# Layer norm ahead of the turned weights, and the copies of x held back, at the start of a selective-scan kernel

## The chip, the cores and the metric

The kernel runs on one core of a Trainium2 chip. Its time is the device time in microseconds (us), the median of several runs. Five engines with queues of their own take part: TensorE (PE, whose weight loads are listed as PEld), VectorE (DVE), ScalarE (ACT), GpSimd (POOL) and SyncE (SP), which here only issues transfers (DMAs). They wait for each other through semaphores.

## The reference

x is 8 batches of 256 channels by 1024 tokens. Twelve layers are applied one after the other, each to all batches. What one layer computes, cut to its core:

```python
xn = (x - mu) / jnp.sqrt(var + LN_EPS) * ln_g + ln_b
xp = jnp.einsum('bld,ed->ble', xn, pw) + pb
z = jax.nn.silu(xp)
xf = jax.nn.softplus(jnp.einsum('bld,ed->ble', xp, cfw) + cfb)
x1 = _ssm(xf, dbcw, dtpw, dtpb, alog, dp)
xr = xp[:, ::-1, :]
xb = jax.nn.softplus(jnp.einsum('bld,ed->ble', xr, cbw) + cbb)
x2 = _ssm(xb, dbcw, dtpw, dtpb, alog, dp)[:, ::-1, :]
return x1 * z + x2 * z + skip
# in _ssm, with 16 states n for each channel d:
#   h = exp(delta * A) * h + delta * B * x,   y = sum over n of C * h,  result y + x * D
```

## The kernel before, in words

Channels lie on the 128 partitions (two groups of them), tokens in the free dimension. One batch of one layer is an item, `it`; there are 96. For each item the scan is cut in 64 tiles (2 channel groups by 2 directions by 16 states), each 128 by 1024: ACT makes exp(delta * A) (line 500), PE spreads a row of B over the partitions (656), DVE multiplies (791) and scans (807), POOL multiplies by the row of C (352), and PE adds the tiles up (666). Beside the tiles of one item, the next item is prepared: layer norm, projection, two "conv" products with softplus, the small products that give delta, B and C. In which tile slot each step of the preparation stands is written down by hand in the `..._AT` tables.

Only the first item has nothing to stand beside. Its preparation is written by `run_layers` (236), which every engine calls with its own pieces, so it gives the order of each engine's queue. Before, that order was:

- `load_raw(0)`: ACT issues 13 small transfers with the first layer's weights: the square matrix of the projection (436), the rows for B, C and delta (447 to 449), A (451) and seven vectors (453). The vectors go one value to a partition.
- `weights(part, 0, 0)` for six parts: PE turns the matrices (transposes through `ident`, 634) in `bank0` and `bank1` of PSUM, and ACT copies them out (465). `raw_w` holds one square matrix at a time, so when the first is turned, ACT issues the load of the second (436), and after that one the third. Then the bias product (641), `pbias` (481) and the scaling of the projection's weights by the layer norm's gain (485).
- `prepare(k, 0, 0)` for k from 0 to 63. Layer norm comes first: two halves (h0 and h1, 512 tokens each) of mean on PE (684; the same line serves all products over channels), subtraction on DVE (821), square on ACT (520), variance on PE (684), Ln and Exp on ACT (599, 601), product on POOL (368). Then comes the projection, PE 684 `w,wt`, and its way out, ACT 526; and then the rest of the preparation.
- `begin()`, and the first tile slots.

SP issues the load of the first batch into `pre` (294), then eight transfers of 1 MB that copy x into the output (314; each item's result is later added to the output in place), and then the load of the second batch, for which it waits on `delta_ready`. POOL waits for all eight copies (`primed`, 347) before its first product of the preparation.

The mean and the variance use `bank0` and `bank1`, and so do the turned weights. All of it writes the same two banks of PSUM.

Of the kernel before, what the change touches and what calls it, by code (L numbers as in the profile page):

```python
# [17 lines left out]
def conv_seq_kernel(nc, x, ln_g, ln_b, proj_w, proj_b, convf_w, convf_b, convb_w, convb_b,  # L18
                    dbc_w, dtp_w, dtp_b, A_log, D_param, out):
    LAYERS, D = ln_g.shape  # L20
    NB, _, HH, WW = x.shape
    T = HH * WW
    DT = D // P
    NH = T // HALF
# [5 lines left out]
    TILES = GROUPS * DT  # L30
# [15 lines left out]
    FIRST = 6  # L46
# [8 lines left out]
    VAR_AT, RSTD_AT, NORM_AT = (9, 11), (11, 15), (9, 16)  # L55
    PROJ_AT, XP_AT = (15, 15, 19, 19), (16, 16, 19, 19)
# [14 lines left out]
    AHEAD = 3  # L71
    N_VEC = 7
    G_, B_, PB_, CFB_, CBB_, DTB_, DP_ = range(N_VEC)
    RAW_DMAS = 4 + 1 + 1 + N_VEC
# [4 lines left out]
    with ExitStack() as ctx:  # L79
# [3 lines left out]
        def sem(name):  # L83
            return ctx.enter_context(nc.semaphore(name))
# [64 lines left out]
        raw_loaded = sem("raw_loaded")  # L149
        square_loaded = sem("square_loaded")  # L150
# [14 lines left out]
        logvar = sem("logvar")  # L165
# [23 lines left out]
        primed = sem("primed")  # L189
# [35 lines left out]
        def early(it, n):  # L225

            return isinstance(it, int) and it < n
# [5 lines left out]

        def run_layers(weights, slots, prepare, begin, tail, load_raw, e, first=FIRST):
            def no_weights(part):
                pass

            def turn(it, b, s, more, next_weights=no_weights):  # L240

                slots(it, s, first, TILES, more > 0, next_weights)
                if more:
                    slots(it + 1, 1 - s, 0, first, more > 1, no_weights, b)
                else:
                    tail(it, s, b)

            load_raw(0)
            for part in range(PARTS):
                weights(part, 0, 0)  # L250
            for k in range(TILES):
                prepare(k, 0, 0)
            begin()
            slots(0, 0, 0, first, True, no_weights)
            with e.Fori(0, LAYERS - 1) as layer:
                load_raw(layer + 1)
                with e.Fori(0, NB // 2 - 1) as pair:
                    it = layer * NB + pair * 2
                    turn(it, pair * 2, 0, 2)
                    turn(it + 1, pair * 2 + 1, 1, 2)  # L260
                it = layer * NB + (NB - 2)
                turn(it, NB - 2, 0, 2, lambda part: weights(part, layer + 1, it + 2))
                turn(it + 1, NB - 1, 1, 2)
            last = (LAYERS - 1) * NB
            with e.Fori(0, NB // 2 - 1) as pair:
                it = pair * 2 + last
                turn(it, pair * 2, 0, 2)
                turn(it + 1, pair * 2 + 1, 1, 2)
            turn(last + NB - 2, NB - 2, 0, 1)
            turn(last + NB - 1, NB - 1, 1, 0)  # L270
# [5 lines left out]
        @block.sync  # L276
        def _(sp):
            def load_c(it, k, s):

                sp.wait_ge(p_ready, tiles(it, k + 1 - NC))  # L280
                d, n = (k // NS) % DIRS, k % NS
                sp.dma_start(c_sb[k % NC][:], c_rows[s, d, NS + n:NS + n + 1, :].to_broadcast([P, T])
                             ).then_inc(c_loaded[k % NC], 16)

            def load_b(it, k, s):
                d, n, i = (k // NS) % DIRS, k % NS, SHARED.index(k)
                sp.wait_ge(h_ready, tiles(it, max((SHARED[i - 1] + 1) if i else (SHARED[-1] + 1 - TILES), -SEED)))
                sp.dma_start(v_sb[:], c_rows[s, d, n:n + 1, :].to_broadcast([P, T])).then_inc(vb_loaded, 16)

            def load_x(n, src, b):  # L290

                if not early(n, 1):
                    sp.wait_ge(delta_ready, (n - 1) * 2 + 1)
                sp.dma_start(pre[:], src[b]).then_inc(x_loaded, 16)

            def step(it, b, src, ahead=True):
                s = b % 2
                sp.wait_ge(c_stored, it * 32 + 32)
                for k in range(TILES):
                    if k + B_AHEAD in SHARED:  # L300
                        load_b(it, k + B_AHEAD, s)
                    load_c(it, k, s)
                    if k == LOADX_AT and ahead:
                        if b < NB - 2:
                            if src is out_d:
                                sp.wait_ge(stored, (it + 3 - NB) * 16)
                            load_x(it + 2, src, b + 2)
                        else:
                            sp.wait_ge(stored, (it + 3 - NB) * 16)
                            load_x(it + 2, out_d, b + 2 - NB)  # L310

            load_x(0, x_d, 0)
            for b in range(NB):
                sp.dma_start(out_d[b], x_d[b]).then_inc(primed, 16)
            load_x(1, x_d, 1)
            for b in range(NB):
                step(b, b, x_d)
            with sp.Fori(1, LAYERS - 1) as layer:
                for b in range(NB):
                    step(layer * NB + b, b, out_d)  # L320
            last = (LAYERS - 1) * NB
            for b in range(NB):
                step(last + b, b, out_d, b < NB - 2)
            sp.wait_ge(stored, 16 * (last + NB))
# [3 lines left out]
        def _(pool):  # L328
# [15 lines left out]
            pool.wait_ge(consts_clear, 5)  # L344
            pool.sem_inc(consts_ready, 1)
            pool.sem_inc(p_ready, SEED)
            pool.wait_ge(primed, 16 * NB)

            def product(it, k, s):
                pool.wait_ge(h_ready, tiles(it, k + 1))  # L350
# [69 lines left out]
            def tail(it, s, b):  # L420
                pool.wait_ge(gated, it * DT + DT)
                nc.gpsimd.memset(v_sb[:, 0:1], 0.0)
                finish(it, s, b)

            run_layers(nothing, slots, prepare, nothing, tail, nothing, pool)


        @block.scalar
        def _(act):
# [177 lines left out]
                    if more:  # L607
                        prepare(k - AHEAD, it + 1, 1 - s)

            run_layers(weights, slots, prepare, nothing, nothing, load_raw, act, FIRST + AHEAD)  # L610


        @block.tensor
        def _(pe):
# [3 lines left out]
            def weights(part, layer, n):  # L618
                for j in range(4):
                    if part != PE_TURNS[j]:  # L620
                        continue
                    if j == 0:
                        pe.wait_ge(raw_loaded, (layer + 1) * (16 * RAW_DMAS))
                        pe.wait_ge(dtp_out, n * (2 * FILLS))
                    if j > 1:
                        pe.wait_ge(turned_out, layer * 4 + (j - 1))
                    if j != 1:
                        pe.wait_ge(square_loaded, layer * 48 + (0, 0, 1, 2)[j] * 16 + 16)
                    for q in range(4):
                        if j != 1:  # L630
                            src = raw_w[:, q % DT, (q // DT) * P:(q // DT + 1) * P]
                        else:
                            src = raw_dbc[:, q * P:(q + 1) * P] if q < DT else raw_dtp[:, q - DT, :]
                        mm = pe.transpose(bank[j % 2][:, q * P:(q + 1) * P], src, ident[:])
                    mm.then_inc(turned, 1)
# [135 lines left out]
            def begin():  # L771
                rep_b(0, 0, 0)
                rep_b(0, 1, 0)
# [2 lines left out]
                for k in range(TILES - LAG, TILES):  # L776
                    add_up(it, k)

            run_layers(weights, slots, prepare, begin, tail, nothing, pe)


        @block.vector
# [88 lines left out]
```

## Time and profile before

| | us |
|---|---|
| median of 3 runs | 21142.09 |
| lowest and highest | 21125.18, 21143.07 |
| profiled execution, own time | 21148.16 |
| its span, first to last instruction | 21146.5 |

The profile is of one execution, 6 us above the median. Its page gives busy times over the whole span; the change lies in the first 140 us of it, so the rows that matter come from views of that stretch: the chain of waits (each step followed back to what released it), the instructions in order of time, the transfers with their times to landing, and windows with the busy times and the granted clock of TensorE (1.00 is its higher level of 2.4 GHz, 0.50 the lower of 1.2 GHz).

### The profile page before, as it was taken

The page shows a single profiled execution, that of the slowest core. Times are in us where ns is not written, and L with a number is a line of the kernel's source. Part 1 is how long each engine was busy: PE and PEld are TensorE (multiplying, and loading weights), DVE is VectorE, ACT ScalarE, POOL GpSimd, SP SyncE. Part 2 cuts the span into 40 slices and gives each one's busy share as a digit, 9 for nine tenths or more (in the row PEclk, how much of TensorE's full clock was granted, in tenths as well). Part 3 has the DMA queues.
Part 4 walks back from the last instruction along what each step waited for, and adds up shares of the span by engine and source line. Part 5 has one row for each costly group of instructions (what it writes and reads, how often), then busy time and mean ns, then how long its engine had stood idle before and what let it go on. Part 6 is the DMA issues. An engine that isn't in the chain of part 4 may idle for free.

```text
span 21146.5 us, 192534 instructions
## 1 busy us (share of the span) xinstructions
PE 18486.7 (87%) x46368; PEld 7537.6 (36%) x46368; DVE 20040.8 (95%) x11904; ACT 11624.6 (55%) x12409; POOL 19961.2 (94%) x8174
## 2 busy tenths in 40 slices
PE   7888888888888888888888888888888888888888
PEld 3333333333333333333333333333333333333333
DVE  7999999999999999999999999999999999999999
ACT  5555555555555555555555555555555555555554
POOL 7999999999999999999999999999999999999998
PEclk9999999999999999999999999999999999999999
DMA  4555555555555555555555555555555555555555
GB/s 160 183 186 183 186 185 183 187 183 190 180 186 185 185 185 181 189 183 181 189 181 185 184 184 185 185 187 180 187 185 184 184 184 187 182 185 185 186 185 176
DMA packets 1101818, 3886.20 MB, mean 184 GB/s; under 512 B 147584, under 2 KB 158336, under 8 KB 1100416
## 3 DMA queue, kind: packets, MB, share of 16 engines
q1 hardware_dynamic: 1023616, 3733.38, 50.2%
q0 software_dynamic: 26112, 100.67, 2.6%
q10 hardware_dynamic: 50688, 36.88, 0.7%
q8 instruction: 463, 7.59, 0.1%
q14 instruction: 939, 7.69, 0.1%
HBM read 3744.62 MB, written 134.22 MB: 183 GB/s over the span
## 4 chain that ended last, share of the span: by engine, by line
issue 35%; POOL 20%; DVE 19%; PE 17%; DMA 4%; ACT 4%; DVEq 1%; ACTq 1%; POOLq 0%; SPq 0%
DVE ring L807 12%; POOL ring L352 11%; PE y L666 10%; DVE bv L791 5%; DMA c<-c_rows 4%; PE bv L656 3%; POOL delta L392 3%; PE bank L684 3%; ACT dA L500 2%; POOL parts L382 1%; POOL v L360 1%; DVE w L821 1%; POOL u L400 1%; PE bank L731 1%; POOL dbc L377 1%
## 5 line engine op out<-in xcount | busy, mean ns | idle before, releaser
L352 POOL TENSOR_TENSOR ring<-ring,c 128x1024 f32<-128x1024 f32 x6144 | 14326.7, 2372 | 218.9 <-DVE ring L807 214.5
L666 PE MATMUL y<-ring,ident 128*128 128x512 f32 x24576 | 11788.8, 607 | 621.3 <-POOL ring L352 527.8
L807 DVE TENSOR_TENSOR_SCAN ring<-dA,bv 128x1024 f32<-128x1024 f32 x5376 | 12024.4, 2272 | 100.3
L500 ACT ACTIVATE dA<-delta,a_step 128x1024 f32<-128x1024 f32 x5376 | 6022.4, 1146 | 2835.7 <-DVE ring L807 2241.8
L791 DVE TENSOR_TENSOR bv<-u,bv 128x1024 f32<-128x1024 f32 x5376 | 6333.3, 1214 | 842.5 <-POOL u L400 396.1
L666 PEld LDWEIGHTS y<-ring,ident 128*128 128x128 f32 x24576 | 4756.5, 195 | 4961.0 <-issue 3524.0
L656 PE MATMUL bv<-parts,select 128*128 128x512 bf16 x10752 | 3303.5, 389 | 1853.9 <-DVE ring L807 1836.9
L656 PEld LDWEIGHTS bv<-parts,select 128*128 128x128 bf16 x10752 | 729.9, 99 | 5758.4 <-DVE ring L807 5152.3
L500 ACT ACTIVATE bv<-delta,a_step 128x1024 f32<-128x1024 f32 x768 | 859.5, 1119 | 2441.7 <-DVE ring L807 2325.2
L360 POOL TENSOR_TENSOR v<-u,v 128x1024 f32<-128x1024 f32 x768 | 1812.3, 2360 | 128.8 <-DMA v<-c_rows 127.7
L807 DVE TENSOR_TENSOR_SCAN ring<-bv,v 128x1024 f32<-128x1024 f32 x768 | 1739.3, 2265 | 31.0 <-ACT bv L500 31.0
L684 PE MATMUL bank<-z,wt 128*128 128x512 f32 x3072 | 1442.5, 592 | 0.8 <-ACT z L526 0.8
L368 POOL TENSOR_TENSOR w<-w,tmp 128x1024 f32<-128x1024 f32 x192 | 453.4, 2362 | 776.1 <-ACT tmp L601 776.1
L504 ACT ACTIVATE tmp<-bank,vec 128x512 f32<-128x512 f32 x768 | 525.5, 684 | 1154.0 <-PE bank L684 927.4
L504 ACT ACTIVATE pre<-bank,vec 128x512 f32<-128x512 f32 x768 | 527.4, 687 | 924.5 <-PE bank L684 571.8
L731 PE MATMUL bank<-dbc,wt_dbc 128*128 128x512 f32 x1536 | 775.1, 606 | 119.8 <-ACT delta L505 114.3
L684 PEld LDWEIGHTS bank<-z,wt 128*128 128x128 f32 x3072 | 583.5, 190 | 735.9 <-issue 731.9
L684 PE MATMUL bank<-pre,mean_w 128*128 128x512 f32 x1536 | 734.2, 601 | 2.0 <-ACT wt L485 1.3
L684 PE MATMUL bank<-w,wt 128*128 128x512 f32 x1536 | 690.4, 592 | 1.7 <-POOL w L368 1.7
L520 ACT ACTIVATE pre<-w 128x1024 f32<-128x1024 f32 x192 | 202.9, 1057 | 772.7 <-DVE w L821 772.7
L552 ACT COPY dbc<-bank 128x512 f32<-128x512 f32 x384 | 220.2, 574 | 636.5 <-POOL parts L382 397.2
L526 ACT ACTIVATE z<-bank,pbias 128x512 f32<-128x512 f32 x384 | 251.6, 680 | 522.2 <-PE bank L684 522.2
(65 smaller groups left out, 10688.8 us busy)
## 6 DMA issues: line engine op xcount, KB each, us to landing
c<-c_rows SPq DMA_DIRECT2D x6144, 512.0 KB, 4.4
v<-c_rows SPq DMA_DIRECT2D x768, 512.0 KB, 4.9
out_dram<-z POOLq DMA_DIRECT2D x96, 1024.0 KB, 11.9
pre<-out_dram SPq DMA_DIRECT2D x88, 1024.0 KB, 5.2
c_rows<-dbc ACTq DMA_DIRECT2D x192, 128.0 KB, 1.9
pre<-in_x_dram SPq DMA_DIRECT2D x8, 1024.0 KB, 5.1
out_dram<-in_x_dram SPq DMA_DIRECT2D x8, 1024.0 KB, 18.2
raw_w<-in_L_conv_proj_w_dram ACTq DMA_DIRECT2D x12, 256.0 KB, 5.6
```

The source lines that it names most:

```text
L352: nc.gpsimd.tensor_tensor(ring[k % NR][:], ring[k % NR][:], c_sb[k % NC][:], ALU.mult).then_inc(p_ready, 1)
L360: nc.gpsimd.tensor_tensor(v_sb[:], u_of(d, s)[:, c, :], v_sb[:], ALU.mult).then_inc(vp_ready, 1)
L368: nc.gpsimd.tensor_tensor(wh, wh, tmp[:, 0:1, half(h)].to_broadcast([P, DT, HALF]), ALU.mult).then_inc(normed, 1)
L392: nc.gpsimd.tensor_tensor(delta_of(d, s)[:], delta_of(d, s)[:], scratch[j][:], ALU.add).then_inc(delta_ready, 1)
L500: nc.scalar.activation(to[:], delta_of(d, s)[:, c, :], ACT.Exp, scale=a_step[s][:, c, n:n + 1]).then_inc(da_ready, 1)
L504: nc.scalar.activation(scratch[j][:, e, half(h)], bank[i % 2][:], ACT.Abs, bias=bias).then_inc(abs_done, 1)
L656: mm = pe.matmul(bv[k % 2][:, half(h)], select[:, n:n + 1].to_broadcast([P, P]), parts_of(d, s)[:, half(h)], start=True, stop=True)
L666: mm = pe.matmul(y[:, half(h)], ident[:], ring[k % NR][:, half(h)], start=(k % HALF_TILES == 0), stop=(k % HALF_TILES == HALF_TILES - 1), ...
L684: mm = pe.matmul(dst[:], lhs(c), rhs[:, c, half(h)], start=(c == 0), stop=(c == DT - 1))
L731: pe.matmul(bank[i % 2][:], wt_dbc[:, DT + e, :], dbc[:, half(h)], start=True, stop=True).then_inc(dtp_ready, 1)
L791: nc.vector.tensor_tensor(bv[k % 2][:], u_of(d, s)[:, c, :], bv[k % 2][:], ALU.mult).then_inc(v_ready, 1)
L807: nc.vector.tensor_tensor_scan(h, a, b, 0.0, ALU.mult, ALU.add).then_inc(h_ready, 1)
```

## The change

`run_layers` gets an argument `alone`: that many steps k of the first item's preparation are placed ahead of the six parts of `weights`, the rest behind. PE passes min(PROJ_AT) = 15, ACT passes RSTD_AT[1] + 1 = 16: on both, exactly the layer norm. SP waits for the first layer's weights (`raw_loaded`, and all three square matrices in `square_loaded`) before it issues the copies of x into the output. PE's first turn of layer 0 waits until ACT has read both variances out of the banks (`logvar`). POOL's wait for the copies moves from ahead of its preparation to `begin`, ahead of its first tile.

```diff
-        def run_layers(weights, slots, prepare, begin, tail, load_raw, e, first=FIRST):
+        def run_layers(weights, slots, prepare, begin, tail, load_raw, e, first=FIRST, alone=0):
...
             load_raw(0)
+
+            for k in range(alone):
+                prepare(k, 0, 0)
             for part in range(PARTS):
                 weights(part, 0, 0)
-            for k in range(TILES):
+            for k in range(alone, TILES):
                 prepare(k, 0, 0)
             begin()
...
             load_x(0, x_d, 0)
+            sp.wait_ge(raw_loaded, 16 * RAW_DMAS)
+            sp.wait_ge(square_loaded, 48)
             for b in range(NB):
                 sp.dma_start(out_d[b], x_d[b]).then_inc(primed, 16)
             load_x(1, x_d, 1)
...
             pool.sem_inc(p_ready, SEED)
-            pool.wait_ge(primed, 16 * NB)
...
-            run_layers(nothing, slots, prepare, nothing, tail, nothing, pool)
+            def begin():
+                pool.wait_ge(primed, 16 * NB)
+
+            run_layers(nothing, slots, prepare, begin, tail, nothing, pool)
...
-            run_layers(weights, slots, prepare, nothing, nothing, load_raw, act, FIRST + AHEAD)
+            assert RSTD_AT[1] < min(XP_AT)
+            run_layers(weights, slots, prepare, nothing, nothing, load_raw, act, FIRST + AHEAD, RSTD_AT[1] + 1)
...
                         pe.wait_ge(dtp_out, n * (2 * FILLS))
+                        if early(layer, 1):
+                            pe.wait_ge(logvar, NH)
...
-            run_layers(weights, slots, prepare, begin, tail, nothing, pe)
+            assert max(VAR_AT) < min(PROJ_AT)
+            run_layers(weights, slots, prepare, begin, tail, nothing, pe, alone=min(PROJ_AT))
```

PE's queue at the start of the program, before: the turns of the weights (634), the bias product (641), the mean and the variance (684 with `pre`), and then the projection (684 with `w,wt`). `x_loaded` is the landing of the first batch, `raw_loaded` and `square_loaded` those of the weights.

```order
L634 MATMUL bank<-ident,raw_w 128x128 [waits dtp_out,square_loaded,raw_loaded,consts_ready]
L634 MATMUL bank<-ident,raw_w 128x128 x3
L634 MATMUL bank<-ident,raw_dbc 128x128 x2
L634 MATMUL bank<-ident,raw_dtp 128x128 x2
L634 MATMUL bank<-ident,raw_w 128x128 [waits square_loaded,turned_out]
...
L641 MATMUL bank<-vec,wt 128x1 [waits vec_copied,turned_out]
L641 MATMUL bank<-vec,wt 128x1 x3
L684 MATMUL bank<-pre,mean_w 128x512 [waits x_loaded,bias_ready,dtp_out,scaled,turned_out]
...
L684 MATMUL bank<-w,wt 128x512 [waits logvar,normed]
```

The same queue now, with the new line numbers (644 is the old 634, 651 the old 641, 694 the old 684):

```order
L694 MATMUL bank<-pre,mean_w 128x512 [waits dtp_out,x_loaded,consts_ready]
L694 MATMUL bank<-pre,mean_w 128x512
...
L694 MATMUL bank<-pre,mean_w 128x512 [waits centred,squared]
L694 MATMUL bank<-pre,mean_w 128x512
L644 MATMUL bank<-ident,raw_w 128x128 [waits logvar,square_loaded,dtp_out,raw_loaded]
L644 MATMUL bank<-ident,raw_w 128x128 x3
L644 MATMUL bank<-ident,raw_dbc 128x128 x2
L644 MATMUL bank<-ident,raw_dtp 128x128 x2
...
L651 MATMUL bank<-vec,wt 128x1 x3
L694 MATMUL bank<-w,wt 128x512 [waits normed,bias_ready,logvar,scaled,turned_out]
```

The eight products of the layer norm have moved ahead of everything that needs weights, and the projection now stands right behind the bias product.

ACT's queue behind its 13 weight transfers, now (527 is the old 520, the square; 606 and 608 the old 599 and 601; 477 to 492 the handling of the weights, 443 the load of the next square matrix):

```order
L460 DMA raw_vec<-in_L_conv_D_param_dram 128x2x1
L527 ACTIVATE pre<-w 128x2x512 [waits centred] x2
L606 ACTIVATE tmp<-bank,eps 128x512 [waits delta_ready,var_ready]
L608 ACTIVATE tmp<-tmp 128x512 [waits logvar]
L606 ACTIVATE tmp<-bank,eps 128x512 [waits delta_ready,var_ready]
L608 ACTIVATE tmp<-tmp 128x512 [waits logvar]
L477 ACTIVATE a_cur<-raw_a 128x32 [waits a_ready,raw_loaded]
L480 COPY vec<-raw_vec 128x14 [waits diag_ready,dtp_out]
L443 DMA raw_w<-in_L_conv_convf_w_dram 128x2x256 [waits turned]
L472 COPY wt<-bank 128x512
```

The six instructions of the layer norm, which stood behind the scaling of the weights (485), now stand between the last weight transfer and the first use of what those transfers bring. From the first tile on, the rows of all engines are the same as before.

## Rows read from the trace of the kernel before

**Rows 1.** The page: span, busy times, and the shares of the chain.

```profile
span 21146.5 us, 192534 instructions
PE 18486.7 (87%) x46368; PEld 7537.6 (36%) x46368; DVE 20040.8 (95%) x11904; ACT 11624.6 (55%) x12409; POOL 19961.2 (94%) x8174
DVE ring L807 12%; POOL ring L352 11%; PE y L666 10%; DVE bv L791 5%; DMA c<-c_rows 4%; PE bv L656 3%; POOL delta L392 3%; PE bank L684 3%; ACT dA L500 2%; POOL parts L382 1%; POOL v L360 1%; DVE w L821 1%; POOL u L400 1%; PE bank L731 1%; POOL dbc L377 1%
```

**Rows 2.** Chain of waits, first 48 us: start us, us, what.

```profile
7.42 0.53 ACTq L453
7.97 2.16 ACTq L453
...
23.28 12.88 DMA raw_vec<-in_L_conv_D_param_dram
...
36.25 1.10 PE bank L634 x4
...
37.37 2.62 DMA raw_w<-in_L_conv_convf_w_dram
...
41.25 2.74 DMA raw_w<-in_L_conv_convb_w_dram
...
45.22 1.51 PE bank L641 x8
```

**Rows 3.** Transfers of the first 60 us: KB each, median us to landing.

```profile
out_dram<-in_x_dram SPq DMA_DIRECT2D x8, 1024.0 KB, 18.2
pre<-in_x_dram SPq DMA_DIRECT2D x1, 1024.0 KB, 4.9
...
raw_vec<-in_L_conv_D_param_dram ACTq DMA_DIRECT2D x1, 1.0 KB, 12.9
```

**Rows 4.** Chain of waits from 48 us.

```profile
48.05 6.70 PE bank L684 x8
...
60.86 7.15 PE bank L684 x16
```

**Rows 5.** Single instructions in order of time: start us, us, what [idle before].

```profile
0.87 0.43 SPq L294 DMA_DIRECT2D pre<-in_x_dram  x1
...
23.28 3.63 ACTq L453 DMA_DIRECT2D raw_vec<-in_L_conv_D_param_dram  x1
...
53.10 1.06 ACT L520 ACTIVATE pre<-w 128x1024 f32<-128x1024 f32 x1 [5.14 <-DVE w L821]
...
59.16 0.69 ACT L599 ACTIVATE tmp<-bank,eps 128x512 f32<-128x512 f32 x1 [0.84 <-PE bank L684]
...
113.76 0.39 SPq L294 DMA_DIRECT2D pre<-in_x_dram  x1
...
137.63 4.67 POOL L352 TENSOR_TENSOR ring<-ring,c 128x1024 f32<-128x1024 f32 x2 [4.66 <-DVE ring L807]
```

**Rows 6.** The second layer's weight transfers: last issue, and its landing (140 to 180 us).

```profile
158.40 0.57 ACTq L453 DMA_DIRECT2D raw_vec<-in_L_conv_D_param_dram  x1
```

```profile
raw_vec<-in_L_conv_D_param_dram ACTq DMA_DIRECT2D x1, 1.0 KB, 2.8
```

**Rows 7.** Stretches: busy us of PE, PEld, DVE, ACT, POOL, clock, DMA share, GB/s.

```profile
48.00:52.00 4.00, 3.95 (x5) 1.83 (x6) 0.16 (x1) 0.00 (x0) 0.00 (x0) 1.00 0.00 0
104.00:110.00 6.00, 2.80 (x8) 0.96 (x6) 0.00 (x0) 5.54 (x6) 4.16 (x3) 1.00 0.00 0
110.00:116.00 6.00, 4.16 (x8) 1.26 (x8) 0.00 (x0) 5.84 (x11) 5.92 (x2) 1.00 0.28 62
...
119.00:122.00 3.00, 0.00 (x0) 0.00 (x0) 0.00 (x0) 2.73 (x2) 1.61 (x2) 0.50 0.98 366
```

**Rows 8.** The same four turns in the running kernel, in order of time.

```profile
1634.17 0.60 PE L634 MATMUL bank<-ident,raw_w 128*128 128x128 f32 x4
```

**Rows 9.** The copies of x: issue times min/median/max, then landing.

```profile
L314 SPq DMA_DIRECT2D out_dram<-in_x_dram x8: 602/648/2509, 1.4 to 8.1; - x8
...
DMA to landing us min/median/max: 7.4/18.2/27.4
```

## The prediction

> **What bounds the kernel now.** I read the page first. DVE is busy for 95% of the span and POOL for 94% [rows 1], but the diff touches only the first item's preparation, so the whole-span shares say little about it. They do say one thing: from the first tile on the engines chase each other through semaphores, nothing there waits for a fixed moment, and the rows of every engine from that point on are unchanged. A microsecond taken out of the way to the first tile therefore comes off the end, one for one. The question is how many are on that way.
>
> For that I read the chain of waits over the first 48 us [rows 2]. It runs through ACT's 13 weight transfers. The first eight leave ACT's queue by 7.42 + 0.53 = 7.95 us, about half a microsecond each. The ninth takes 2.16 us to issue, and the last is issued only at 23.28 us and lands 12.88 us later. So the first turn on PE starts at 36.25 us. Next I looked for what else moved data then: the eight copies of x, 1 MB each, issued from 1.4 us on [rows 9] and landing a median 18.2 us after issue [rows 3]. The last one, issued at 8.1 us, lands at most 27.4 us later, at 35.5 us [rows 9]. The same 1 KB transfer for the second layer, with only the c rows for company, takes 0.57 us to issue and 2.8 us to land [rows 6], against 12.9 us here [rows 3]. The copies are what holds the weights up.
>
> Behind the first turn the chain has two stretches. The weights: 36.25 us to the first mean at 48.05 us, 11.80 us, of which 2.62 and 2.74 us are waits for the second and third square matrix [rows 2, 4]. The layer norm: 48.05 to the first projection at 60.86 us, 12.81 us [rows 4]. ACT's second Ln, the one that frees `bank1`, ends at 59.16 + 0.69 = 59.85 us, 11.80 us after the first mean [rows 5]. (The two 11.80 are a coincidence.)
>
> The layer norm needs only x. x was issued at 0.87 us and landed 4.9 us later, at 5.8 us [rows 3, 5]: it then lay there for 42 us.
>
> **The change, part by part.**
>
> Copies held back. The first eight issues already run at about half a microsecond each beside the copies. Five more at up to 0.57 us [rows 6] end at 7.95 + 5 × 0.5 = 10.5 us, the last issued at about 9.9 us, and with 2.8 us to land the weights are there at 12.7 us instead of 36.2 us. Bounds: the first batch of x still travels until 5.8 us, so the landing can't be read off exactly; from 12 us to (if the issues stay as slow as before) 36 us. I take 12.7, since the row that resembles it most, [rows 6], is as small as the transfer is.
>
> Layer norm first. PE starts the mean at 5.8 us. DVE and ACT follow with the distances of before: the first square started 5.05 us after the first mean (53.10 − 48.05) [rows 4, 5], so ACT is wanted at 10.9 us, and its queue is through with the issues at about 10.5 us. That is a margin of only 0.4 us; every microsecond by which the issues end later goes straight onto the path. The second Ln ends at 5.8 + 11.8 = 17.6 us. The weights landed at 12.7 us, so the later of the two is the layer norm, and the new wait on `logvar` is the one that ends last: PE's first turn starts at 17.6 us. The two small ACT instructions that handle A and the vectors stand behind the second Exp, and finish while PE turns. POOL's second product ends some 3 us after the second Ln and is hidden under the turns.
>
> Weights, unchanged in length: 17.6 + 11.8 = 29.4 us for the first projection, against 60.86 us. That is 31.5 us off the path.
>
> POOL's wait. It no longer stands ahead of the layer norm's product. The copies are issued once the third square matrix has landed: before, at 41.25 + 2.74 = 43.99 us, now 18.65 us earlier, at 25.3 us. They took 35.5 − 1.4 = 34.1 us in company of the weights, so they land by 59.4 us. POOL's first tile product, behind which the wait now stands, started at 137.63 us before [rows 5] and comes at about 108 us. The cover is 49 us, cost nothing. Between 25 and 59 us no other transfer of the kernel is on the way. Behind the copies on SP's queue stands the load of the second batch, which waits for `delta_ready`, and went out at 113.76 us before [rows 5], about 84 us now. If the copies were that late, SP's first c rows would be late too; they would need more than twice their time.
>
> TensorE's clock is the one term that is neither. In 48 to 54 us the passes of the mean go at the lower level's pace: eight take 6.70 us, 0.84 us each, and the projection's sixteen take 7.15 us, 0.45 us each [rows 4]. (The clock column says 1.00 at 48 to 52 us [rows 7]; there is no change recorded before that, and the pace is the better witness.) So PE begins on the lower level and reaches the higher one in the course of the layer norm. That it does now as well, and 5.8 to 17.6 us keeps its price. But then the turns come as three short bursts with waits of 2.6 and 2.7 us for matrices between them. If the level falls there, the projection's first eight passes cost 8 × (0.84 − 0.45) = 3.1 us more than in the row. If it holds, the turns themselves are shorter, four in 0.60 instead of 1.10 us [rows 2, 8]: 0.5 us for each of three, and about half of the bias product's 1.51 us, 2.3 us in all. For holding speak 104 to 116 us, where PE was busy for 2.80 and 4.16 of 6 us and the clock stayed at 1.00; for falling, 119 to 122 us, at 0.50 with PE idle [rows 7]. At 0.60 us for four [rows 8], three sets make PE busy for 1.8 us in the first 6 us of turns, and there is less behind them: thinner than either of the stretches that held, and not as empty as the one that fell. I take: fallen by the third turn, risen again during the projection, and the first two turns 0.5 us quicker each.
>
> The Trainium skill has a rule that points the same way (TensorE: Matmul & The Clock Gate, Part 4: PE-mode transpose): transposes don't count as activity for the clock in the way that products do. By it the higher level would be lost early in the turns and none of them would be quicker, and the gain would be 31.5 − 3.1 = 28.4 us. No row of this trace shows a clock kept or lost by turns alone.
>
> The sum: 31.5 − 3.1 + 2 × 0.5 = 29.4 us. Bounds of the same mechanism: 28.4 us (all turns at the lower pace) to 31.5 + 2.3 = 33.8 us (level held). The profiled execution, 21148.2 us, would become 21118.8; the median of the runs is 6 us below it, and the same gain gives 21142.1 − 29.4 = 21112.7 us. That is 0.14%. A measurement of this kernel can tell about 0.2%, 42 us, from no change, so the likeliest case lies within it.
>
> **Rivals.**
>
> The issues stay slow. If the seven vectors, which go one value to a partition, hold up ACT's queue by themselves, the last is issued at about 23 us, ACT is free at 26.9 us (23.28 + 3.63 us of issue [rows 5]), and the layer norm, whose squares now stand behind the issues, is held up with it: the first square at 26.9 instead of 53.10 us, the second Ln at 33.7 us. The weights land at 36.2 us as before, and only the layer norm's 12.8 us are gained: 21129 us. For it: the slow issues are all vectors. Against: the first two vectors were fast, and [rows 6]. The Trainium skill (DMA: Bandwidth & Descriptors, Rules for kernel authors) says that a transfer whose last dimension isn't contiguous becomes one descriptor per element, which is why this rival isn't absurd; here only the row of the second layer bears on it, and speaks against.
>
> Slower. The one place where something small could cost much is SP: its queue has two waits more ahead of the loops, so its program lies a little later in memory, and it issues all rows of c and v. The chain has 4% of the span in the landing of c rows, some 850 us [rows 1], or 0.12 us for each of the 6912 loads of c and v. Should the shifted program make each come later, 4 ns apiece eat the 29.4 us and 10 ns apiece (8% of that wait) make the kernel slower by 0.2%: 21185 us. Against it: the same loop executes alike, and three runs lie within 18 us.
>
> More than forecast, by over 42 us: 33.8 us is the most that the start can give; the rest would have to come from the scatter of runs or from c rows that land sooner: 21095 us.
>
> The change does nothing: the copies hold back what follows. That would need copies lasting past 108 us; excluded by 49 us.
>
> **How the numbers follow.** Forecast mechanism, 28 to 34 us off: 0.80. Slow issues, 13 us off: 0.06. More than 42 us off by the measurement: 0.09. Steady state a little worse, so that the time lies around before: 0.03, and slower by over 0.2%: 0.02. Within 0.2% are the first, the second and the fourth, 0.89; faster 0.09; slower 0.02. The range takes the mechanism's bounds, 21108 to 21114, widened by the scatter of medians (three runs lie 18 us apart, so some 9 us to a side) and up to the slow issues: 21098 to 21130.
>
> **What would show it.** The copies of x issued at about 25 us, not 1.4; the last vector issued by 10.5 and the weights landed by 13 us; the first mean at 5.8 us; the first turn at 17.6 us, released by ACT's second Ln and not by a transfer; the projection at about 28.5 us, its first passes 0.85 us long; the first tile product at about 108 us; the tiles behind with the same waits. It would be wrong if the first square starts well behind 11 us because ACT is still issuing, if the first turn is released by a vector's landing, or if POOL waits at its first tile for the copies.

## The result, and the profile after

Over 20 runs each, the changed kernel took 21101.3 us (21090.35 to 21119.58) and the kernel before 21132.87 us (21118.74 to 21145.63). The ratio is 0.9985, with a 95% interval of 0.9979 to 0.9992: 31.6 us off. The forecast was 29.4 us off, ratio 0.9986. Against the 42 us called tellable beforehand, that is no change; the 20 runs are enough to tell it from nothing. The time lies in the forecast's range of 21098 to 21130 us, 11.4 us below its 21112.7. Of these, 9.2 us come from the base: the forecast started from the median of three runs, 21142.09 us, where 20 runs give 21132.87. The gain itself was 2.2 us more than forecast.

The runs scatter by some 30 us, as much as the change brings, so the start of the program is judged by a mark in the trace instead: the start of DVE's first multiplication. Here it is before and then after (start us, us, what, idle before it and its releaser).

```profile
133.00 2.36 DVE L791 TENSOR_TENSOR bv<-u,bv 128x1024 f32<-128x1024 f32 x2 [77.01 <-POOL u L400]
```

```profile
103.68 2.36 DVE L802 TENSOR_TENSOR bv<-u,bv 128x1024 f32<-128x1024 f32 x2 [91.54 <-POOL u L404]
```

The mark moved by 29.3 us, which is the forecast to a tenth (the forecast named the time and not the mark, so this takes it that all of the gain lies ahead of the mark; the exactness is partly luck, as the steps below show). The rows of the start after the change, in order of time: ACT's transfers of the third and of the last vector (the ninth and thirteenth of the 13 that `raw_loaded` counts; the square matrix ahead of them is counted apart), PE's mean (8 passes), the first square, the variance, the second Ln and the first turn.

```profile
5.80 5.08 PE L694 MATMUL bank<-pre,mean_w 128*128 128x512 f32 x8 [5.80 <-DMA pre<-in_x_dram]
...
7.58 0.49 ACTq L460 DMA_DIRECT2D raw_vec<-in_L_conv_proj_b_dram  x1
...
9.66 0.49 ACTq L460 DMA_DIRECT2D raw_vec<-in_L_conv_D_param_dram  x1
10.46 1.06 ACT L527 ACTIVATE pre<-w 128x1024 f32<-128x1024 f32 x1 [8.30 <-DVE w L832]
...
11.57 3.70 PE L694 MATMUL bank<-pre,mean_w 128*128 128x512 f32 x8 [0.69 <-ACT pre L527]
...
15.30 0.69 ACT L606 ACTIVATE tmp<-bank,eps 128x512 f32<-128x512 f32 x1 [0.37 <-PE bank L694]
...
16.24 0.63 PE L644 MATMUL bank<-ident,raw_w 128*128 128x128 f32 x4 [0.98 <-ACT tmp L606]
```

Where the kernel before took 2.16 [rows 2] to 5.19 us to issue each vector from the third on, there is now 0.49 us. The first turn is released by `tmp L606`, the Ln, no longer by a vector's landing. The transfers of this stretch (KB each, median us to landing), to be set beside [rows 3]:

```profile
out_dram<-in_x_dram SPq DMA_DIRECT2D x8, 1024.0 KB, 15.9
pre<-in_x_dram SPq DMA_DIRECT2D x1, 1024.0 KB, 4.8
...
raw_vec<-in_L_conv_D_param_dram ACTq DMA_DIRECT2D x1, 1.0 KB, 2.2
```

The last vector lands 2.2 us after issue instead of 12.9. The rest of the way to the projection, and where the new arrangement loses something:

```profile
19.70 1.09 PE L644 MATMUL bank<-ident,raw_w 128*128 128x128 f32 x4 [2.39 <-DMA raw_w<-in_L_conv_convf_w_dram]
...
23.63 5.46 SPq L319 DMA_DIRECT2D out_dram<-in_x_dram  x8
23.69 1.09 PE L644 MATMUL bank<-ident,raw_w 128*128 128x128 f32 x4 [2.91 <-DMA raw_w<-in_L_conv_convb_w_dram]
...
27.61 9.55 PE L694 MATMUL bank<-w,wt 128*128 128x512 f32 x16 [1.34 <-ACT wt L492]
...
82.56 3.75 PE L741 MATMUL bank<-dbc,wt_dbc 128*128 128x512 f32 x4 [0.73 <-ACT delta L512]
```

The projection's 16 passes take 9.55 us where they took 7.15 [rows 4], and the four passes at 82.56 us take 3.75 us where the same ones took 2.25 us before:

```profile
113.39 2.25 PE L731 MATMUL bank<-dbc,wt_dbc 128*128 128x512 f32 x4 [1.42 <-ACT delta L505]
```

Both are TensorE's clock. In windows (columns as in [rows 7]: PE busy first, clock third from the end):

```profile
16.00:18.00 2.00, 1.06 (x8) 0.86 (x8) 0.00 (x0) 1.52 (x5) 2.00 (x2) 1.00 0.02 4
18.00:19.00 1.00, 0.00 (x0) 0.00 (x0) 0.00 (x0) 0.40 (x1) 1.00 (x1) 0.94 0.79 235
20.00:24.00 4.00, 1.09 (x6) 0.72 (x5) 0.00 (x0) 0.58 (x1) 0.00 (x0) 0.50 0.23 66
24.00:28.00 4.00, 2.66 (x13) 2.60 (x12) 0.00 (x0) 1.79 (x5) 0.00 (x0) 0.50 0.73 226
28.00:32.00 4.00, 4.00 (x5) 1.43 (x5) 0.00 (x0) 0.60 (x1) 0.00 (x0) 0.50 1.04 339
32.00:34.00 2.00, 2.00 (x6) 0.91 (x5) 0.00 (x0) 0.33 (x2) 0.00 (x0) 0.87 0.99 338
```

The level falls just before 19 us, in PE's first wait for a square matrix, and is back only after 32 us, five microseconds into the projection.

Step by step, in us:

| | before | forecast | after |
|---|---|---|---|
| last vector landed | 36.2 | 12.7 | 11.9 (9.66 + 2.2) |
| first mean | 48.05 | 5.8 | 5.80 |
| second Ln over | 59.85 | 17.6 | 15.99 |
| first turn | 36.25 | 17.6 | 16.24 |
| first projection | 60.86 | 28.4 | 27.61 |
| projection's 16 passes | 7.15 | 10.2 | 9.55 |
| mark | 133.00 | 103.6 (133.00 less 29.4) | 103.68 |

One more thing has to be read before the experiments. The two profiled executions differ by 48.9 us in span (21146.5 and 21097.6), but only 29.3 lie ahead of the mark. Behind it the kernel before took 21013.5 us and the changed one 20993.9 us, with the same instructions in the same order. Most of these 19.6 us is the choice of execution: the profiled one of before, 21148.16 us, is 15.3 us above the median of its 20 runs and above all of them, and that of the changed kernel, 21099.31 us, is 2.0 us below its median. Whether any of the rest belongs to the change was a question for the runs.

### The profile page after: what moved, and what is told of

Its sections match the earlier page's. It is cut to its first block, busy times and chain, and to the rows that moved or that the text cites. A ratio compares the mean times of both kernels' runs of the same rounds, so it can differ in the third digit from the quotient of the medians.

```text
span 21097.6 us, 191673 instructions
## 1 busy us (share of the span) xinstructions
PE 18408.8 (87%) x45506; PEld 7540.0 (36%) x46368; DVE 20038.9 (95%) x11904; ACT 11624.8 (55%) x12409; POOL 19962.6 (95%) x8174
## 4 chain that ended last, share of the span: by engine, by line
issue 34%; DVE 20%; PE 19%; POOL 17%; ACT 4%; DMA 4%; DVEq 1%; ACTq 1%; POOLq 0%; SPq 0%
DVE ring L818 13%; PE y L676 11%; POOL ring L356 10%; DVE bv L802 6%; DMA c<-c_rows 4%; PE bv L666 3%; PE bank L694 3%; POOL delta L396 3%; ACT dA L507 2%; POOL parts L386 1%; PE bank L741 1%; DVE w L832 1%; POOL u L404 1%; POOL v L364 1%; POOL dbc L381 1%
## 5 line engine op out<-in xcount | busy, mean ns | idle before, releaser
L666 PE MATMUL bv<-parts,select 128*128 128x512 bf16 x9890 | 3111.5, 390 | 1915.7 <-DVE ring L818 1856.0
## 6 DMA issues: line engine op xcount, KB each, us to landing
out_dram<-z POOLq DMA_DIRECT2D x96, 1024.0 KB, 11.9
```

Source lines behind the costliest of these rows:

```text
L666: mm = pe.matmul(bv[k % 2][:, half(h)], select[:, n:n + 1].to_broadcast([P, P]), parts_of(d, s)[:, half(h)], start=True, stop=True)
```

## The experiments

Eight versions and a repeat of both kernels give ten further profiles; all are judged by the mark, and those with a ratio by their time as well. The others (seven more issues, the two busy versions, the repeat of before) ran once. Line numbers differ by a few between versions.

**The copies held back, alone.** Layer norm back behind the weights, and no `logvar` wait.

```diff
-            run_layers(weights, slots, prepare, nothing, nothing, load_raw, act, FIRST + AHEAD, RSTD_AT[1] + 1)
+            run_layers(weights, slots, prepare, nothing, nothing, load_raw, act, FIRST + AHEAD)
...
-                        if early(layer, 1):
-                            pe.wait_ge(logvar, NH)
...
-            run_layers(weights, slots, prepare, begin, tail, nothing, pe, alone=min(PROJ_AT))
+            run_layers(weights, slots, prepare, begin, tail, nothing, pe)
```

> The copies of x wait for the weights and POOL's wait is moved, but the layer norm stays behind the turned weights. The mark is the start of DVE's first multiplication: 133.00 us before, 103.68 us with the whole change. If the copies are what held the weights up, these land at 11.9 us, as with the whole change, and the rest follows with the distances of before: turns from 11.9, first mean at 23.7, projection at 36.5 us, the clock already high there, mark at 108.6 us, 24 us off the time. Rival: the half that counts is the order. Then holding the copies alone gives little, and the mark stays above 120 us.

Its PE rows (first turn, mean, projection) and the mark:

```profile
11.74 1.09 PE L642 MATMUL bank<-ident,raw_w 128*128 128x128 f32 x4 [11.74 <-DMA raw_vec<-in_L_conv_D_param_dram]
...
23.67 5.42 PE L692 MATMUL bank<-pre,mean_w 128*128 128x512 f32 x8 [1.34 <-ACT wt L492]
...
35.63 7.13 PE L692 MATMUL bank<-w,wt 128*128 128x512 f32 x16 [2.15 <-POOL w L372]
```

```profile
108.98 2.36 DVE L800 TENSOR_TENSOR bv<-u,bv 128x1024 f32<-128x1024 f32 x2 [78.62 <-POOL u L404]
```

The mark is at 108.98 us, 24.0 us earlier than before and 0.4 us from what was expected; the time is 0.9991 of before (0.9982 to 1.0, so by time alone it is only just not told from 1). The last vector lands by 11.74 us and releases the turns: the copies of x were what held the weights up. The projection's passes take 7.13 us here: with the layer norm right ahead of them, the clock is high.

**The layer norm first, alone.** SP issues the copies at once, as before.

```diff
             load_x(0, x_d, 0)
-            sp.wait_ge(raw_loaded, 16 * RAW_DMAS)
-            sp.wait_ge(square_loaded, 48)
             for b in range(NB):
```

> The layer norm first, but the copies issued at once as before. ACT's squares now stand behind the slow issues of the vectors: first square at 26.9 us although its input lies ready at about 10.4 us; second Ln over at 32 to 34 us. The weights land at 36.2 us, the turns start there, and the projection at 48 us, on the lower clock level (2.4 us more, as measured with the whole change): mark at 122.6 us, some 10 us off the time. Rival: with the layer norm out of the way the order alone brings most of the gain, mark below 110 us.

DVE's first subtraction, whose result the squares read, ACT's last weight transfer and its squares, then PE's first turn and the mark:

```profile
9.63 1.22 DVE L830 TENSOR_TENSOR w<-pre,bank 128x1024 f32<-128x1024 f32 x1 [9.63 <-PE bank L692]
...
22.06 5.23 ACTq L458 DMA_DIRECT2D raw_vec<-in_L_conv_D_param_dram  x1
27.33 2.00 ACT L525 ACTIVATE pre<-w 128x1024 f32<-128x1024 f32 x2 [25.18 <-issue]
```

```profile
36.05 0.66 PE L642 MATMUL bank<-ident,raw_w 128*128 128x128 f32 x4 [2.38 <-DMA raw_vec<-in_L_conv_D_param_dram]
```

```profile
123.19 2.36 DVE L800 TENSOR_TENSOR bv<-u,bv 128x1024 f32<-128x1024 f32 x2 [109.83 <-POOL u L402]
```

The squares start the moment ACT's queue is through, 16 us after their input lay ready (DVE had written it by 10.9 us). The mark is at 123.19 us, 9.8 us off; the time is 0.9995 of before (0.9986 to 1.0004), which can't be told from 1. The releaser shown for the squares is "issue": the engine waited for nothing but its own queue of transfers. This is how the first rival of the prediction would have looked, though it would have been worth less than the 12.8 us counted for it: 9.8 us, with the projection's passes at 9.51 us here too.

The two halves give 24.0 and 9.8 us alone and 29.3 us together. Once the copies are out of the way, the order is worth 5.3 us, because the turns then wait for the Ln (16.24 instead of 11.74 us) and the projection runs at the lower level.

**POOL's wait put back.** The whole change, with this line ahead of the preparation again.

```diff
             pool.sem_inc(p_ready, SEED)
+            pool.wait_ge(primed, 16 * NB)
```

> The whole change, but POOL keeps its wait for the copies ahead of the preparation. The copies land at 28.5 + 24.4 = 52.9 us, so POOL's first product of the layer norm starts at 52.9 instead of 15.0 us, the projection at 55.3 instead of 27.6 us, and the mark comes at 131.4 us: the gain is gone but for 2 us. Rival: POOL is not on the way, since its product is needed only when the turns are through at 27.6 us, and the mark stays near 104 us.

POOL's first product, and the mark:

```profile
52.98 4.64 POOL L373 TENSOR_TENSOR w<-w,tmp 128x1024 f32<-128x1024 f32 x2 [50.27 <-DMA out_dram<-in_x_dram]
```

```profile
131.59 2.36 DVE L803 TENSOR_TENSOR bv<-u,bv 128x1024 f32<-128x1024 f32 x2 [119.18 <-POOL u L405]
```

The mark is at 131.59 us, 0.2 us from what was expected, and the time is 1.0 of before (0.9991 to 1.0009). Moving this one wait is a condition of the whole change: without it, the delayed copies take back all but 1.4 us. In the changed kernel they land by 28.5 + 24.4 = 52.9 us, as here, and POOL starts its first tile product at 108.36 us, 4.68 us behind the mark, as before (137.63 against 133.00): it doesn't wait for them.

**SP's program shifted.** The kernel before, with the two waits of SP behind the copies, where both are long met.

```diff
             load_x(1, x_d, 1)
+            sp.wait_ge(raw_loaded, 16 * RAW_DMAS)
+            sp.wait_ge(square_loaded, 48)
```

> The kernel before, with the two new waits of SP behind the copies, where both have long been met: nothing moves but the place of SP's program. My account: mark at 133.0 us, time as before within the scatter of 9 us. Rival, SP's shifted loops bring each row of c and v some nanoseconds later or sooner: the time leaves that of before by 20 us or more (the two profiles, before and after, differ by 19.6 us behind the first tile).

The mark is at 133.15 us, and the time 1.0 of before (0.9991 to 1.0009). The rival "slower" of the prediction is not there: its lightest form, 29.4 us lost to later c and v rows, lies outside this interval, which reaches 19 us to either side. A few us could not be seen. Behind the mark this kernel took 21138.5 − 133.15 = 21005.4 us, 8 us less than the first profile of before.

**Seven more issues ahead of the layer norm.** The whole change, and ACT issues the vectors once more, to a spare tile (its declaration and semaphore are left out here).

```diff
+                if isinstance(layer, int) and layer == 0:
+                    for i, vd in enumerate((ln_g, ln_b, proj_b, convf_b, convb_b, dtp_b, D_param)):
+                        act.dma_start(spare_vec[:, i, :], vd[one].rearrange("o (c p) -> p (o c)", p=P),
+                                      allow_slow_non_contiguous=True).then_inc(spare_loaded, 16)
```

> The whole change, and ACT issues seven more vectors of 1 KB, to a spare tile, behind the first layer's weights. At 0.52 us each its queue is through at 13.8 instead of 10.15 us. My account, that the first square starts 0.3 us after the last issue and has no more slack than that: first square at 13.8 instead of 10.46 us, and the mark (DVE's first multiplication) 3.4 to 4.9 us later, at 107.1 to 108.6 us, the upper end if TensorE's clock falls during the longer wait. Rival: the layer norm is not on the way, since the weights' turns wait for other things, and the mark stays at 103.7 us.

ACT's last issue and its squares, and the first turn:

```profile
13.25 0.49 ACTq L466 DMA_DIRECT2D spare_vec<-in_L_conv_D_param_dram  x1
13.79 2.00 ACT L533 ACTIVATE pre<-w 128x1024 f32<-128x1024 f32 x2 [11.63 <-DVE w L838]
```

```profile
21.07 0.63 PE L650 MATMUL bank<-ident,raw_w 128*128 128x128 f32 x4 [0.98 <-ACT tmp L612]
```

The squares moved to 13.79 us as expected, right behind the last issue (13.25 + 0.49 us). The releaser shown for them, DVE's subtraction, was done at 10.84 us, so it was ACT's own queue that ended last. Behind them the first turn moved from 16.24 to 21.07 us, 4.8 us, more than the 3.3 us of the delay, because the clock fell in PE's longer wait and the variance took 5.20 instead of 3.70 us. But the mark is at 106.64 us, only 3.0 us later, below the range expected. Of the 4.8 us, 1.0 came back in the projection (8.51 instead of 9.55 us), 0.3 in the turns, and the rest later. The margin of ACT's queue is as thin as said. That the clock would give a part back was not foreseen.

**PE kept busy among the turns, by products and by turns.** Both are the whole change and one addition. `busy` is called ahead of the second and third square matrix and ahead of the scaling; its results go into `y`, which nothing reads yet (a product of 128x512 is listed as two passes).

```diff
+            def busy(n):
+                for i in range(n):
+                    pe.matmul(y[:, half(i % 2)], mean_w[:], pre[:, 0, half(i % 2)], start=True, stop=True)
...
+                    if early(layer, 1) and j > 1:
+                        busy(j)
...
+                    if early(layer, 1):
+                        busy(1)
```

In the second version its body is four turns for each product: `pe.transpose(y[:, (i % 4) * P:(i % 4 + 1) * P], mean_w[:], ident[:])`.

> The whole change, and while PE waits for the square matrices and for the scaling it forms 2, 3 and 1 needless products of 128x128 by 128x512 into the sums' bank, which nothing reads. My account, that idle time among the turns lost the clock: it stays at 1.00, the turns take 0.60 us for four, the projection starts at 26.0 us and takes 7.15 instead of 9.55 us: mark at 99.7 us. Rival: the clock falls all the same, or the products are in the way: mark at 103.7 us or later.

> As busy_products, but the needless work is 8, 12 and 4 turns of 128x128 through the identity (0.15 us each at the higher level). If turns keep the clock as products do: level held, mark at 99.7 us. If turns do not count as activity in the same way: the clock falls at about 19 us as with the change alone, and the mark is at 103.7 to 105 us.

With products, windows and the projection:

```profile
18.00:24.00 6.00, 5.18 (x20) 2.51 (x18) 0.00 (x0) 1.87 (x5) 2.55 (x2) 1.00 0.29 86
24.00:28.00 4.00, 3.36 (x17) 1.96 (x17) 0.00 (x0) 1.79 (x5) 0.00 (x0) 1.00 0.44 132
28.00:36.00 8.00, 7.22 (x18) 3.05 (x17) 0.00 (x0) 2.75 (x4) 0.00 (x0) 1.00 1.03 335
```

```profile
27.41 7.10 PE L702 MATMUL bank<-w,wt 128*128 128x512 f32 x16 [0.38 <-ACT wt L492]
```

The level holds, and the projection takes 7.10 us. From the first turn at 17.58 us to the projection pass 9.83 us instead of 11.37. So with work in the waits the level isn't lost: the idle time among the turns is what loses it, and that costs 1.5 + 2.4 = 4.0 us (rounded). The mark is at 100.93 us and not at 99.7: the first turn itself came 1.3 us later than in the change alone, since the level rose later in the mean (a moment that differs from execution to execution). With turns:

```profile
18.00:26.00 8.00, 4.75 (x41) 4.15 (x39) 0.00 (x0) 2.64 (x7) 2.23 (x1) 1.00 0.31 75
26.00:28.00 2.00, 1.16 (x3) 0.61 (x3) 0.00 (x0) 0.81 (x3) 0.00 (x0) 0.78 0.85 328
28.00:30.00 2.00, 2.00 (x3) 0.71 (x3) 0.00 (x0) 0.00 (x0) 0.00 (x0) 0.50 1.04 356
```

Neither of the two outcomes written down beforehand came. The level held from 18 to 26 us, where PE did almost nothing but turns, and where the change alone had lost it at 19 us; then it fell in the projection, whose passes took 8.80 us, and the mark is at 101.67 us. PE was busy for 4.75 of 8 us here, against 5.18 of 6 with products, so the amounts were not equal and the kind of work is not singled out. What this run does not support is that turns count for nothing. The moment of the fall in the second version has no repeat.

**All three square matrices at once.** A version that the first wait after 17 us points to: the second and third matrix go into the still unused `u0`, issued by SP right behind x.

```diff
+        first_raw = (raw_w[:], u0[:, :, 0:D], u0[:, :, D:2 * D])
...
             load_x(0, x_d, 0)
+            for j in (1, 2):
+                sp.dma_start(first_raw[j], (convf_w, convb_w)[j - 1][0:1].rearrange("o (c p) d -> p (o c) d", p=P)
+                             ).then_inc(square_loaded, 16)
...
-                    if j in (0, 2):
+                    if j in (0, 2) and not early(layer, 1):
                         load_square(j // 2 + 1, one)
...
-                        pe.wait_ge(square_loaded, layer * 48 + (0, 0, 1, 2)[j] * 16 + 16)
+                        pe.wait_ge(square_loaded, 48 if early(layer, 1) else layer * 48 + (0, 0, 1, 2)[j] * 16 + 16)
```

> The whole change, and for the first layer the second and third square matrix are issued by SP right behind the first batch of x, into the still unused tile u0, instead of one after the other into raw_w. The two waits of 2.4 and 2.9 us for them go, and with them the idle time in which the clock fell; the turns are then paced by ACT's copies. The copies of x start at about 12 us. Projection at 21.3 instead of 27.6 us; mark at 97.4 us if the clock falls as before, at 95.0 us if it holds. Rival: something else ends last there (POOL's second product at 19.7 us, ACT's copies), and less than 3 us are gained. The time changes by under 0.05% against the whole change, less than can be told.

```profile
18.41 1.14 PE L649 MATMUL bank<-ident,u 128*128 128x128 f32 x8 [0.24 <-ACT wt L476]
19.74 1.05 PE L656 MATMUL bank<-vec,wt 128*128 128x1 f32 x8 [0.19 <-ACT wt L476]
22.13 7.11 PE L699 MATMUL bank<-w,wt 128*128 128x512 f32 x16 [1.34 <-ACT wt L496]
```

```profile
95.36 2.36 DVE L807 TENSOR_TENSOR bv<-u,bv 128x1024 f32<-128x1024 f32 x2 [82.35 <-POOL u L408]
```

The waits for matrices are gone, the level holds (7.11 us), and the mark is at 95.36 us, against 95.0 expected for that case: 8.3 us earlier than with the whole change, 37.6 us earlier than before. The time is 0.9986 of before (0.9977 to 0.9995). By the mark this is the best version; by time it can't be told from the changed kernel, whose ratio was 0.9985. The edit takes away the waits and the fall of the clock together, and the two were not measured apart here.

**Both kernels once more.**

> The changed kernel once more. The start should be the same to some tenths: mark at 103.4 to 104.0 us, unless the clock's level changes at other moments, which may move it by 1 to 2 us. Behind the mark, profiles so far lasted from 20987 to 21044 us, with no order that follows the edits; if that stretch varies from execution to execution by itself, it differs from the 20993.9 us of the first profile by 10 us or more in either direction. Rival: the 19.6 us by which it was shorter than before belongs to the change, and it is 20994 within 5 us again.

> The kernel before once more: mark at 133.0 us within 1.5. If the stretch behind the mark varies by itself, it is not 21013.5 us but anywhere from 20985 to 21045. Rival, the stretch belongs to the kernel: 21013.5 within 5 us.

The marks are at 104.10 (0.1 us beyond what was expected) and 134.06 us, 30.0 us apart. So the mark itself moves by 0.4 to 1.1 us from execution to execution, well below the shifts of 3.0 us and more that are read from it above; the 1.4 us left with POOL's wait put back are hardly more than that. The changed kernel took 0.9989 of before (0.998 to 0.9998). Behind the mark the changed kernel took 21106.1 − 104.1 = 21002.0 us, 8.1 us more than the first time, and the kernel before 21144.4 − 134.1 = 21010.3 us, 3.2 us less. The difference of 19.6 us shrank to 8.3. Taken by the words written down beforehand, the changed kernel's repeat meets neither case (within 5 us, or 10 us and more away), and that of before meets the rival's, within 5 us. So these two runs don't show that the stretch varies by itself; that rests on the other profiles and on the scatter of the runs. Over all twelve profiles that stretch ranges from 20987.3 us (copies held) to 21044.5 us (busy products), though all run the same instructions there. The three with the start of before have a mean of 21009.7 us, the nine others one of 21007.1 us. Without the 21044.5, the other eight have a mean of 21002.4 us and are spread over 24 us. That is too much scatter to say whether a few microseconds behind the mark belong to the change.

The trace shows where the longest stretch lost its time, though not why. In that run POOL, one of the two busiest engines, waited 150.1 us in all for one kind of transfer to land, `v<-c_rows`, and in the eleven others 113.0 to 131.9 us, 123.1 in the mean. That is 27 us more, in a stretch 40 us longer than the mean of the others. It also has the lowest mean clock of all, 0.976, against 0.979 in the first one of before. Repeats of one kernel show the same side by side: of the changed kernel's 20 runs, the 13 at a mean clock of 0.979 took 21098.9 us on average and the five at 0.978 took 21113.2 us; of 15 runs of the kernel before, the six at 0.979 took 21133.0 us and the eight at 0.978 took 21145.1 us; in a set of 33 the same groups were 2.5 us apart. Longer runs tend to be those with less of the higher level. Which of the two brings about the other wasn't tried.

## Why the prediction was right

- **The weights' landing.** Forecast 12.7 us, measured 11.9 us; the issues dropped to 0.49 us each. Holding the copies alone gave 24.0 us at the mark, so this step carries most of the gain.
- **The layer norm first, bound by x.** First mean at 5.80 us, and the new wait on `logvar` did end last ahead of the turns. It ended 1.6 us sooner than said: the eight passes of the mean took 5.08 us instead of 6.70, since the higher level came sooner (the weight loads of its passes are 0.85 us apart up to 8.5 us and 0.43 us from 9.0 us on). The prediction had taken over the old price of starting low as if it were fixed.
- **ACT's margin.** Forecast 0.4 us; ACT's last issue ended at 10.15 us and the first square started at 10.46 us, a margin of 0.3 us. Seven more issues pushed the square to the end of the queue.
- **The weights' length.** Counted as 11.8 less 1.0 us for two quicker sets of turns; it took 11.37 us. The prediction had the level fall by the third square matrix, and it fell before the second: only the turns ahead of 18 us were quick (0.63 us for four), those at 19.70 us already took 1.09 us. With the Ln's 1.6 us, less 0.2 between Ln and turn, this puts the projection 33.3 us ahead of before, where 32.5 had been counted.
- **The clock in the projection.** 3.1 us forecast, 2.4 measured, and the run with products confirmed the cause. The prediction left the clock out further on, and there it missed 1.5 us: the four passes at 82.56 us fell in a stretch at the lower level (0.50 from 82 us on), where before the level had dropped only at about 119 us, some 3 us after the same passes were over. So the sum was 33.3 − 2.4 − 1.5 = 29.3 us (rounded), and the forecast's 29.4 was 31.5 − 3.1 + 1.0. Two errors of a microsecond and a half cancelled: 0.8 us more gained at the projection's start and 0.7 us less lost in its passes, against the 1.5 us lost further on. That the total came out to a tenth is luck; the mechanism is not.
- **POOL and the copies.** They were issued at 23.63 us (25.3 forecast), landed by 52.9 us (59.4 forecast), and hid under the preparation. The run with the wait put back shows what moving it was worth: 27.9 us.
- **The rivals.** Slow issues from the vectors themselves: not there, 0.49 us each. SP's shifted program: no cost that could be seen, and none of 29 us. The bound of 33.8 us held for the start; the timed gain, 31.6 us and in the repeat some 23 us (by the ratio, 0.9989; the medians are 20.7 us apart), lies around the mark's 29.3, which both intervals hold.
- **The rule on turns.** By the Trainium skill (TensorE: Matmul & The Clock Gate, Part 4: PE-mode transpose) transposes don't count as activity for the clock in the way that products do. The prediction drew from it that the level would be lost early in the turns and none of them would be quicker. The level was lost after the first sets, but these were still quick. Idle time alone explains the loss, and the run that filled the waits with turns held the level for 8 us, so these runs don't bear the rule out as a cause. The sum without quicker turns, 28.4 us off, was 0.9 us below the mark's 29.3.

## What to carry to other kernels

Small transfers that gate the start should not be issued beside bulk copies that are needed late: a 1 KB transfer took 12.9 us beside the copies and 2.2 without them, and the engine that issued it was stuck in the issues. When a bulk transfer is moved later, look for every wait on it: one forgotten wait here would have cost 27.9 of the 29.3 us. And a change worth 0.15% in a kernel whose runs scatter by as much is best judged by a mark in the trace just behind the edited stretch, with timed runs beside it, since the mark says nothing of what comes after.

## What the runs showed of the hardware

- Issuing a small transfer can be slow beside bulk copies. Beside the eight copies of 1 MB, the 1 KB vectors from the third on took 2.1 to 5.4 us each to issue on ACT's queue, and compute instructions behind them waited (the squares until 27.33 us); without the copies, 0.49 us. What in the hardware holds the issue back isn't shown.
- The moment at which TensorE's clock changes level differs between executions of like work: the mean's eight passes, always right after x landed, took from 5.08 to 6.30 us in seven of the executions. That is a scatter of 1.2 us at one such place.
- Turns (transposes) kept TensorE's clock at its higher level from 18 to 26 us with PE busy for 4.75 of 8 us, where with the waits left idle it fell at 19 us (one run with turns).
- Behind the mark, the same instructions took from 20987 to 21044 us, and the longest of the twelve had 27 us more of POOL waiting for `v<-c_rows` to land than the mean of the others.
